# Four graph layers on eight cores: adjacency tile 0 split by VectorE, row sums and degrees moved forward

## The chip, the cores and the metric

The kernel runs on all eight cores of one Trainium2 chip. Each core computes one graph of the batch and nothing passes between cores. The time is the device time of the slowest core, in microseconds (us). TensorE (PE in the profile) multiplies, VectorE (DVE) and ScalarE (ACT) work elementwise and read the accumulators in PSUM, GpSimd (POOL) does powers and issues some DMAs, SyncE (SP) issues the large loads.

## The reference, cut to what matters

Every core has node features x of 1024 nodes by 128 and an adjacency matrix adj of 1024 by 1024. Four residual layers follow one another:

```python
h = relu(layernorm(x)); x = x + L0(h[25 nodes])            # small: 5 groups of the first 25 nodes, two graph convolutions
h = relu(layernorm(x)); x = x + L1(h, adj)                 # adj @ h + eps*h, @ W1 + b1, rmsnorm, silu, @ W2 + b2
h = relu(layernorm(x)); x = x + L2(h, adj)                 # A = D_out^-1/2 adj D_in^-1/2; softplus(xn@W_self + (xn - A xn)@W_neigh)
h = relu(layernorm(x)); x = x + L3(h, adj)                 # relu(D^-1/2 adj D^-1/2 (h @ W.T + b))
```

D_in holds the row sums of adj, its inverse root is needed before layer 2's aggregate can begin.

## The kernel before, in words

The adjacency comes transposed, in eight tiles of 128 rows by 1024 (`raw[:, j, :]`), by SyncE's queue in the order 1 to 7, then 0 (`ORDER`). Tile 0 is last because layer 0 changes the first 25 rows of x, so `h1` of block 0 is known last.

Float32 products take two passes of TensorE. A cheaper exact form splits an operand in a coarse half H (fp32r, rounded) and a fine half L (the rest) and adds three one-pass products, H·H, H·L and L·H (`split_mm`). The coarse half of adj is `adjH` (`split_hi`, ScalarE, which also yields column sums). The fine half `adjL` comes in one of two ways: VectorE subtracts (`split_lo`, the tiles in `LOWS`), or ScalarE writes -H (`negative`) and a DMA of GpSimd's queue adds the raw tile to it (`fine`, the tiles in `FINES`). In layer 1 the tiles in `SPLIT` go through `a1_split`, which also needs both halves of h1 (`h1H` from ScalarE, `h1L` from `h1_low` on VectorE), the others through `a1_tile` in plain float32. Where a plain tile holds the diagonal block, epsilon is added to it (`put_epsilon`, tiles in `SLANT`), for split tiles a product with `epsI` does it (`eps_tile`).

Every engine runs its instructions in the order in which its program has them; semaphores tie the engines together. The order is written by hand and is what the change alters:

- **Start.** TensorE multiplies zeros (`zeros`) to stay busy, then the small layer 0 (`layer0_degrees`, `layer0_biases`, `layer0_gather`, `layer0_hidden`, `layer0_support`, `layer0_spread`) with layer 1's first tiles in between. `turn_columns` and `spread_epsilon` are two small products: they bring the layernorm parameters of layer 2, loaded as rows (`small8`), into columns, and epsilon onto the diagonal.
- **Layer 1, dense part.** Per 128 nodes s: `hidden(s)` (W1), `square` (ScalarE), `weigh` (VectorE), `mean_square_root` (GpSimd), `silu` (ScalarE), `hidden_turn` (transposes), `second` (W2), then VectorE adds into x1 and begins layer 2's norm, whose power is GpSimd's `layer2_norm`. `hidden(s)` waits for `weighted` s-1.
- **Degrees.** VectorE adds the raw tiles up (`add_rows(j)`, seven additions of 128x1024), TensorE sums over the partitions (`row_sums`, a product with ones), VectorE takes them from PSUM (`degrees_in`), GpSimd raises to -1/2 (`degrees`, `dpow`), VectorE multiplies (`scale_of`), and only then can ScalarE scale xn to `v2H` and TensorE begin layer 2's aggregate (`a2_tile`, on the dense part's last turns).

In the trace the line of a helper stands for all its calls: L742 is `put_epsilon`, L714 `add_rows`, L747 `h1_low`, L735 the shift of layer 1's norm, L914 `weigh`, L823 the relu of layer 0's hidden part, L1060 every power of GpSimd, L232, L233 and L235 the three products of `split_mm`, L362 `row_sums`, L371 `hidden_turn`, L381 `second`, L318 `layer0_support`, L334 `turn_columns`. Names lose their numbers, and buffers that share memory show under one name (`h1H` as v2H, `slant` as x).

## Time and profile before

| | us |
|---|---|
| median of 3 runs (97.92 to 100.06) | 99.2 |
| the profiled execution | 99.18 |
| its span, slowest core (core 5) | 97.4 |
| spans of the other cores | 91.6 to 96.2 |
| TensorE busy on core 5 | 85.4 |
| VectorE, ScalarE, GpSimd busy | 64.6, 53.3, 32.8 |

The time is 1.8 us longer than the slowest core's span, and is set by whichever core is last. A busy share is an average over the span, so a stage is read by who waits for whom in it. A row of the timeline has the start, the length, engine, line, operation, out<-in, and in brackets the idle time before it with what ended it. Float32 matmuls stand as two records for each product. Lengths of neighbouring matmuls overlap; the distance between their starts is what each costs.

### The profile page before, as it was taken

The page shows a single profiled execution, that of the slowest core. Times are in us where ns is not written, and L with a number is a line of the kernel's source. Part 1 is how long each engine was busy: PE and PEld are TensorE (multiplying, and loading weights), DVE is VectorE, ACT ScalarE, POOL GpSimd, SP SyncE. Part 2 cuts the span into 40 slices and gives each one's busy share as a digit, 9 for nine tenths or more (in the row PEclk, how much of TensorE's full clock was granted, in tenths as well). Part 3 has the DMA queues.
Part 4 walks back from the last instruction along what each step waited for, and adds up shares of the span by engine and source line. Part 5 has one row for each costly group of instructions (what it writes and reads, how often), then busy time and mean ns, then how long its engine had stood idle before and what let it go on. Part 6 is the DMA issues. An engine that isn't in the chain of part 4 may idle for free.

```text
span 97.4 us, 1534 instructions; the slowest of 8 cores (91.6 to 97.4 us)
## 1 busy us (share of the span) xinstructions
PE 85.4 (88%) x464; PEld 64.4 (66%) x464; DVE 64.6 (66%) x238; ACT 53.3 (55%) x117; POOL 32.8 (34%) x69
## 2 busy tenths in 40 slices
PE   5991999999999998799952999999999969999940
PEld 1330465886657843799832989978888648898920
DVE  4087346159999989974627577878624999930680
ACT  0561709999916946645704566574755273285210
POOL 5017540000019205563487436485600340610000
PEclk9999556999999999999999579999999999999999
DMA  1899999999962999379600660000000000000052
GB/s 19 218 233 336 286 310 338 345 321 266 160 211 18 188 168 202 72 114 205 121 0 0 84 131 0 3 3 0 0 0 7 0 0 0 0 0 0 7 148 68
DMA packets 5264, 11.16 MB, mean 115 GB/s; under 512 B 477, under 2 KB 2789, under 8 KB 5256
## 3 DMA queue, kind: packets, MB, share of 16 engines
q1 hardware_dynamic: 4176, 7.67, 27.3%
q0 software_dynamic: 864, 3.15, 18.3%
q10 hardware_dynamic: 216, 0.25, 1.0%
q8 instruction: 4, 0.07, 0.2%
q14 instruction: 4, 0.03, 0.1%
HBM read 10.54 MB, written 0.52 MB: 114 GB/s over the span
## 4 chain that ended last, share of the span: by engine, by line
PE 74%; DMA 7%; DVE 5%; POOL 4%; ACT 3%; ACTq 2%; issue 2%; POOLq 0%
PE acc L235 9%; PE acc L232 9%; PE acc L233 8%; PE mlp L381 8%; PE acc L255 7%; DMA small<-in_rows 7%; PE acc L252 4%; PE turn L371 3%; PE hid L301 2%; PE turn L240 2%; PE turn L318 2%; PE acc L362 2%; POOL dpow L1060 2%; PE hid L232 1%; PE hid L235 1%
## 5 line engine op out<-in xcount | busy, mean ns | idle before, releaser
L1060 POOL TENSOR_TENSOR rs<-ve,power 128x2 f32<-128x2 f32 (+3 forms) x7 | 5.3, 751 | 28.3 <-DVE ve L728 17.1
L232 PE MATMUL acc<-adjH,v2H 128*128 128x512 f32 x20 | 8.6, 432 | 2.8 <-ACT v2H L561 2.8
L381 PE MATMUL mlp<-weights,sT 128*128 128x128 f32 x64 | 9.5, 297 | 0.0
L381 PEld LDWEIGHTS mlp<-weights,sT 128*128 128x128 f32 x64 | 8.6, 209 | 1.2 <-ACT sT L659 0.9
L659 ACT ACTIVATE sT<-turn 128x512 f32<-128x512 f32 x8 | 4.8, 597 | 8.2 <-PE turn L371 8.2
L240 PE MATMUL turn<-zb 128*128 128x512 bf16 x18 | 7.6, 574 | 1.2 <-DVE zb L750 1.2
L547 ACT ACTIVATE adjH<-raw 128x1024 fp32r<-128x1024 f32 x8 | 8.3, 1041 | 0.0
L235 PE MATMUL acc<-adjH,aggL 128*128 128x256 f32 (+1 forms) x24 | 7.7, 322 | 0.4 <-DVE aggL L1008 0.4
L255 PE MATMUL acc<-raw,h 128*128 128x512 f32 x14 | 8.0, 681 | 0.0
L235 PE MATMUL acc<-adjH,v2L 128*128 128x512 f32 x20 | 7.9, 397 | 0.0
L232 PE MATMUL acc<-adjH,aggH 128*128 128x256 f32 (+1 forms) x24 | 7.9, 329 | 0.0
L233 PE MATMUL acc<-adjL,v2H 128*128 128x512 f32 x20 | 7.8, 392 | 0.0
L555 ACT ACTIVATE h<-x,sh,rs 128x128 f32<-128x128 f32 x8 | 3.4, 487 | 8.0 <-DVE sh L735 8.0
L233 PE MATMUL acc<-adjL,aggH 128*128 128x256 f32 (+1 forms) x24 | 7.7, 320 | 0.0
L714 DVE TENSOR_TENSOR rowsum<-rowsum,raw 128x1024 f32<-128x1024 f32 x6 | 7.3, 1212 | 0.0
L914 DVE TENSOR_TENSOR u<-hid,rows 128x512 f32<-128x512 f32 x8 | 5.4, 687 | 2.5 <-ACT junk L642 2.5
L232 PEld LDWEIGHTS acc<-adjH,v2H 128*128 128x128 f32 x20 | 3.8, 189 | 3.8 <-ACT v2H L561 3.3
L561 ACT ACTIVATE v2H<-xn,sc 128x128 fp32r<-128x128 f32 x8 | 3.2, 403 | 5.4 <-DVE sc L906 3.8
L371 PE MATMUL turn<-ident,u 128*128 128x128 f32 x32 | 5.3, 293 | 0.9 <-ACT u L647 0.9
L552 ACT ACTIVATE adjL<-adjH 128x1024 fp32r<-128x1024 f32 x6 | 6.1, 1041 | 0.0
L647 ACT ACTIVATE u<-u,rrms 128x512 f32<-128x512 f32 x8 | 5.7, 717 | 0.3 <-POOL rrms L1060 0.3
L1102 POOL TENSOR_TENSOR sse<-ss,rms_eps 128x1 f32<-128x1 f32 x8 | 1.7, 216 | 11.9 <-ACT junk L642 11.9
(192 smaller groups left out, 219.7 us busy)
## 6 DMA issues: line engine op xcount, KB each, us to landing
raw<-in_adjT SPq DMA_DIRECT2D x8, 512.0 KB, 13.7
adjL<-in_adjT POOLq DMA_DIRECT2D x6, 512.0 KB, 6.1
w<-in_w SPq DMA_DIRECT2D x2, 640.0 KB, 10.3
out<-w SPq DMA_DIRECT2D x4, 128.0 KB, 1.9
weights<-in_weights SPq DMA_DIRECT2D x1, 448.0 KB, 19.1
rows<-in_rows SPq DMA_DIRECT2D x1, 320.0 KB, 18.1
x<-in_x SPq DMA_DIRECT2D x1, 256.0 KB, 4.5
w<-in_L_gnn_W SPq DMA_DIRECT2D x1, 256.0 KB, 17.7
```

Source lines behind the costliest of these rows:

```text
L232: mm(dst, sH, mH, start=start, stop=False)
L233: mm(dst, sH, mL, start=False, stop=False)
L235: return mm(dst, sL, mH, start=False, stop=stop)
L240: mm(into[:, :], zb[:, 0:P], zb[:, :], start=True, stop=True)
L255: last = mm(acc1[g][:, :], blk(h1, j), half(raw[:, j, :], g), start=j == ORDER[0], stop=j == ORDER[-1])
L371: last = nc.tensor.transpose(blk(turn, h), blk(u[k % 2], h), ident[:, :])
L381: last = mm(mlp[:, 0:D], blk(sT, h), blk(w2, h), start=h == 0, stop=h == KH - 1)
L547: a(adjH[:, j, :], raw[:, j, :], ACT.Copy, accum_out=deg[:, NB + j:NB + j + 1]).then_inc(hi_ready, 1)
L552: a(adjL[:, j, :], adjH[:, j, :].bitcast(F32), ACT.Copy, scale=-1.0).then_inc(negated, 1)
L647: a(u[k % 2][:, :], u[k % 2][:, :], ACT.Silu, scale=rrms[:, k:k + 1]).then_inc(silu_done, 1)
L714: v.tensor_tensor(rowsum[:, :], first, raw[:, j, :], ALU.add).then_inc(summed, 1)
L1060: return gp.tensor_tensor(dst, src, power[0:dst.shape[0], 0:n], ALU.pow)
```

## The change

Tile 0 joins `SPLIT` and `LOWS` and leaves `SLANT` and `FINES`: layer 1 takes it by three fp32r products and one product with `epsI`, VectorE makes its fine half, and a `negative` of ScalarE, a `put_epsilon` of VectorE and a DMA of GpSimd's queue disappear. The row sums no longer add tile 0 in VectorE: TensorE sums `raw` of tile 0 and `rowsum` of the other seven into the same bank. Behind the aggregate's fine half stand the additions of tiles 5, 6 and 7, where those of 7 and 0 stood. The two small products at the start move behind `layer0_hidden`, with VectorE's steps that read them. `degrees_in` moves ahead of the loop over x1, and GpSimd's power with it.

```diff
-SPLIT = [6, 7]
-SLANT = [2, 3, 4, 5, 0]
-LOWS = [6, 7]
-FINES = [1, 2, 3, 0, 4, 5]
+SPLIT = [6, 7, 0]
+SLANT = [2, 3, 4, 5]
+LOWS = [6, 7, 0]
+FINES = [1, 2, 3, 4, 5]
...
             def layer0_support():
                 pe.wait_ge(w20_in, 16)
+                pe.wait_ge(eps_ready, 1)
                 pe.wait_ge(l0_h10, 1)
...
-            def row_sums(g):
-
-                if g == 0:
-                    pe.wait_ge(summed, NB - 1)
-                for k in range(g * HB, (g + 1) * HB):
-                    last = mm(blk(acc2[g], k % HB), blk(rowsum, k), ones[:, :], start=k % HB == 0, stop=k % HB == HB - 1)
-                last.then_inc(rs_mm, 1)
+            def row_sums(part, first, last_part):
+
+                for k in range(NB):
+                    last = mm(blk(acc2[k // HB], k % HB), blk(part, k), ones[:, :], start=first and k % HB == 0,
+                              stop=last_part and k % HB == HB - 1)
+                if last_part:
+                    last.then_inc(rs_mm, 1)
...
-            zeros(10, turn)
+            zeros(8, turn)
             layer0_degrees()
             layer0_biases()
-            zeros(4, turn)
-            turn_columns()
-            spread_epsilon()
-            zeros(3, turn)
+            zeros(9, turn)
             layer0_gather()
             zeros(1, turn)
             a1_tile(1)
             layer0_hidden(range(G0 * C0))
+            turn_columns()
+            spread_epsilon()
+            layer0_support()
             pe.wait_ge(eps_ready, 1)
             eps_tile(ORDER[0])
-            layer0_support()
             a1_tile(2)
...
-            a1_tile(0)
+            a1_split(0)
             hidden(0)
             hidden(1)
-            zeros(4, acc1[0])
+            pe.wait_ge(l0_o, 1)
+            row_sums(raw[:, ORDER[-1], :], True, False)
...
-                if s <= 2:
-                    row_sums(s - 1)
+                if s == 1:
+                    pe.wait_ge(summed, NB - 2)
+                    row_sums(rowsum[:, :], False, True)
...
             relu1(0)
+            h1_high(0)
...
-            dve.wait_ge(eps_mm, 1)
-            v.tensor_copy(cols8[:, :], mlp[:, P:P + NB]).then_inc(cols_done, 1)
-            v.tensor_tensor(epsI[:, :], ident[:, :], mlp[:, 0:P], ALU.mult).then_inc(eps_ready, 1)
...
             v.tensor_scalar(h10[:].rearrange("p i n -> p (i n)"), hid[1][:, 0:G0 * C0 * N0], 0.0, None, ALU.max
                             ).then_inc(l0_h10, 1)
+            dve.wait_ge(eps_mm, 1)
+            v.tensor_copy(cols8[:, :], mlp[:, P:P + NB]).then_inc(cols_done, 1)
+            v.tensor_tensor(epsI[:, :], ident[:, :], mlp[:, 0:P], ALU.mult).then_inc(eps_ready, 1)
             put_epsilon(2)
...
-            negative(0)
...
-            put_epsilon(0)
-            add_rows(5)
+            split_lo(0)
+            h1_low(0)
...
-            add_rows(6)
...
-            add_rows(7)
+            add_rows(5)
+            add_rows(6)
...
-            add_rows(0)
+            add_rows(7)
...
-            weigh(2)
-
...
+            weigh(2)
+            degrees_in()
...
                 if k == 1:
-                    degrees_in()
-                if k == 2:
                     scale_of(slice(0, NB), 1)
...
-            fine(FINES[4])
+            degrees(slice(0, NB), 1)
             for k in range(NB):
...
+                layer2_norm(k)
                 if k == 0:
-                    degrees(slice(0, NB), 1)
-                layer2_norm(k)
-                if k == 1:
-                    fine(FINES[5])
+                    fine(FINES[4])
```

TensorE, from the first zeros to layer 0's support. Before:

```order
1 L240 MATMUL turn<-zb 128x512 x10
2 L278 MATMUL mlp<-in0,a0 25x128
3 L283 MATMUL hid_1<-in0 128x250
4 L240 MATMUL turn<-zb 128x512 x4
5 L334 MATMUL mlp<-ident,small8 128x128
6 L310 MATMUL mlp<-ones,eps1 128x128
7 L240 MATMUL turn<-zb 128x512 x3
8 L290 MATMUL hid_0<-dd,ones 128x125
9 L292 MATMUL hid_0<-mas,h0 128x125
10 L240 MATMUL turn<-zb 128x512
11 L255 MATMUL acc1_0<-raw,h1 128x512
```

The same stretch after:

```order
1 L240 MATMUL turn<-zb 128x512 x8
2 L280 MATMUL mlp<-in0,a0 25x128
3 L285 MATMUL hid_1<-in0 128x250
4 L240 MATMUL turn<-zb 128x512 x9
5 L292 MATMUL hid_0<-dd,ones 128x125
6 L294 MATMUL hid_0<-mas,h0 128x125
7 L240 MATMUL turn<-zb 128x512
8 L255 MATMUL acc1_0<-raw,h1 128x512
9 L255 MATMUL acc1_1<-raw,h1 128x512
10 L303 MATMUL hid_1<-gts,w0 128x125 x10
11 L337 MATMUL mlp<-ident,small8 128x128
12 L312 MATMUL mlp<-ones,eps1 128x128
```

The gather (L290 and L292, now L292 and L294) no longer stands behind the product with `small8`.

VectorE, from the aggregate's fine half to the first blocks of x1. Before:

```order
71 L867 TENSOR_TENSOR aggL<-acc1_0,aggH 128x512
72 L867 TENSOR_TENSOR aggL<-acc1_1,aggH 128x512
73 L714 TENSOR_TENSOR rowsum<-rowsum,raw 128x1024
74 L914 TENSOR_TENSOR u_0<-hid_0,rows 128x512
75 L914 TENSOR_TENSOR u_1<-hid_1,rows 128x512
76 L714 TENSOR_TENSOR rowsum<-rowsum,raw 128x1024
77 L919 TENSOR_TENSOR xb<-x,rows 128x1024
78 L920 TENSOR_TENSOR wsum<-weights 128x128
79 L914 TENSOR_TENSOR u_0<-hid_0,rows 128x512
80 L939 TENSOR_TENSOR x1<-xb,mlp 128x128
```

After:

```order
70 L873 TENSOR_TENSOR aggL<-acc1_1,aggH 128x512
71 L721 TENSOR_TENSOR rowsum<-rowsum,raw 128x1024 x2
72 L921 TENSOR_TENSOR u_0<-hid_0,rows 128x512
73 L921 TENSOR_TENSOR u_1<-hid_1,rows 128x512
74 L721 TENSOR_TENSOR rowsum<-rowsum,raw 128x1024
75 L926 TENSOR_TENSOR xb<-x,rows 128x1024
76 L927 TENSOR_TENSOR wsum<-weights 128x128
77 L921 TENSOR_TENSOR u_0<-hid_0,rows 128x512
78 L931 COPY deg<-acc2_0 128x4
79 L931 COPY deg<-acc2_1 128x4
80 L866 TENSOR_SCALAR dz<-deg 128x8
81 L867 TENSOR_SCALAR dnz<-deg 128x8
```

One addition more stands ahead of the first `weigh` (u_0), and the degrees are read ahead of the first x1.

GpSimd, its steps from the fourth fine half on. Before:

```order
21 L1069 DMA adjL<-in_adjT 128x1024
22 L1102 TENSOR_TENSOR sse<-ss,rms_eps 128x1
23 L1060 TENSOR_TENSOR rrms<-sse,power 128x1
24 L1069 DMA adjL<-in_adjT 128x1024
25 L1102 TENSOR_TENSOR sse<-ss,rms_eps 128x1
26 L1060 TENSOR_TENSOR rrms<-sse,power 128x1
27 L1060 TENSOR_TENSOR dpow<-dsafe,power 128x8
28 L1093 TENSOR_SCALAR va<-mv2a 128x1
```

After:

```order
21 L1075 DMA adjL<-in_adjT 128x1024
22 L1108 TENSOR_TENSOR sse<-ss,rms_eps 128x1
23 L1066 TENSOR_TENSOR rrms<-sse,power 128x1
24 L1066 TENSOR_TENSOR dpow<-dsafe,power 128x8
25 L1108 TENSOR_TENSOR sse<-ss,rms_eps 128x1
26 L1066 TENSOR_TENSOR rrms<-sse,power 128x1
27 L1099 TENSOR_SCALAR va<-mv2a 128x1
```

The degrees' power (`dpow`) now stands ahead of the fourth mean square, and the DMA that stood between two mean squares (row 24 of before) has gone from there: of the six, five are left, the last behind the first norm of layer 2.

## Rows read from the trace of the kernel before

**Rows 1.** The page, busy time and the clock line of 40 slices.

```profile
PE 85.4 (88%) x464; PEld 64.4 (66%) x464; DVE 64.6 (66%) x238; ACT 53.3 (55%) x117; POOL 32.8 (34%) x69
...
PEclk9999556999999999999999579999999999999999
```

**Rows 2.** Spans and granted clock by core.

```profile
core 3: 96.2 us, clock 0.999
...
core 5: 97.4 us, clock 0.947
```

**Rows 3.** Timeline, TensorE, core 5, start: start, length, instructions, idle before.

```profile
9.74 0.79 PE L334 MATMUL mlp<-ident,small 8*128 8x128 f32 x2 [2.05 <-DMA small<-in_rows]
...
19.68 1.91 PE L318 MATMUL turn<-w,h 128*25 128x128 f32 x16 [0.38 <-DVE h L823]
```

**Rows 4.** Timeline, TensorE, core 3, start.

```profile
7.24 1.89 PE L240 MATMUL turn<-zb 128*128 128x512 bf16 x4
...
20.15 1.03 PE L318 MATMUL turn<-w,h 128*25 128x128 f32 x8 [0.38 <-DVE h L823]
```

**Rows 5.** Timeline, VectorE, core 5, start.

```profile
8.71 0.27 DVE L788 TENSOR_TENSOR mas<-ma,di 25x125 f32<-25x125 f32 x1
...
10.60 0.16 DVE L729 TENSOR_SCALAR nm<-mv 128x4 f32<-128x4 f32 x1
13.53 0.29 DVE L795 COPY gsc<-hid 128x125 f32<-128x125 f32 x1 [2.76 <-PE hid L292]
```

**Rows 6.** Timeline, VectorE, core 1, start.

```profile
11.30 0.59 DVE L735 TENSOR_TENSOR sh<-nm,rs 128x4 f32<-128x4 f32 x1 [0.30 <-POOL rs L1060]
...
14.28 0.41 DVE L823 TENSOR_SCALAR h<-hid 128x250 f32<-128x250 f32 x1
```

**Rows 7.** Timeline, TensorE, core 1, start.

```profile
14.84 1.91 PE L318 MATMUL turn<-w,h 128*25 128x128 f32 x16 [1.01 <-DVE h L823]
```

**Rows 8.** Timeline, ScalarE, core 5, tile 0's activations.

```profile
30.16 0.49 ACT L555 ACTIVATE h<-x,sh,rs 128x128 f32<-128x128 f32 x1 [2.90 <-DVE sh L735]
```

**Rows 9.** The chain of waits, end of layer 1's aggregate: start, length, what.

```profile
33.06 0.23 PE acc L235
...
34.60 0.86 PE acc L255 x2
```

**Rows 10.** Timeline, TensorE, core 5, middle.

```profile
37.51 1.04 PE L240 MATMUL acc<-zb 128*128 128x512 bf16 x4
39.46 0.66 PE L371 MATMUL turn<-ident,u 128*128 128x128 f32 x4 [0.91 <-ACT u L647]
...
40.88 1.05 PE L362 MATMUL acc<-ones,rowsum 128*128 128x128 f32 x8
...
49.68 0.39 PE L355 MATMUL hid<-b1R,onesR 128*128 128x512 f32 x1
52.89 0.50 PE L232 MATMUL acc<-adjH,v2H 128*128 128x512 f32 x1 [2.82 <-ACT v2H L561]
...
57.70 0.40 PE L232 MATMUL acc<-adjH,v2H 128*128 128x512 f32 x1
```

**Rows 11.** Timeline, TensorE, core 3, middle.

```profile
53.36 0.50 PE L232 MATMUL acc<-adjH,v2H 128*128 128x512 f32 x1 [2.82 <-ACT v2H L561]
...
56.52 0.40 PE L232 MATMUL acc<-adjH,v2H 128*128 128x512 f32 x1
```

**Rows 12.** Timeline, VectorE, core 5, from the first fine half on.

```profile
28.83 1.22 DVE L703 TENSOR_TENSOR adjL<-raw,adjH 128x1024 fp32r<-128x1024 f32 x1
...
36.74 1.21 DVE L714 TENSOR_TENSOR rowsum<-rowsum,raw 128x1024 f32<-128x1024 f32 x1
...
50.61 0.34 DVE L896 TENSOR_SCALAR xn<-r,mv2b,rs 128x127 f32<-128x127 f32 x1 [2.58 <-POOL rs L1060]
```

**Rows 13.** Timeline, GpSimd, core 5, middle.

```profile
47.69 1.65 POOL L1060 TENSOR_TENSOR dpow<-dsafe,power 128x8 f32<-128x8 f32 x1 [1.70 <-DVE dsafe L863]
...
50.03 0.55 POOL L1060 TENSOR_TENSOR rs<-vb,power 128x1 f32<-128x1 f32 x1
```

More of the change, by code:

```diff
@@ L267, in a1_split @@
                 for g in range(2):
-                    split_mm(acc1[g][:, :], blk(h1H, j), blk(h1L, j), half(adjH[:, j, :], g), half(adjL[:, j, :], g),
-                             False, False, h1_lo, SPLIT.index(j) + 1)
+                    last = split_mm(acc1[g][:, :], blk(h1H, j), blk(h1L, j), half(adjH[:, j, :], g), half(adjL[:, j, :], g),
+                             False, j == ORDER[-1], h1_lo, SPLIT.index(j) + 1)
+                    if j == ORDER[-1]:
+                        last.then_inc(a1_mm, 1)
             def eps_tile(k):
@@ L468, in _ @@
                 a1_tile(j)
-            for j in SPLIT:
+            for j in SPLIT[:2]:
                 a1_split(j)
@@ L611, in _, with h1_high @@
                 relu1(k)
-            for k in SPLIT:
+            def h1_high(k):
                 act.wait_ge(h1_done, ORDER.index(k) + 1)
                 a(blk(h1H, k), blk(h1, k), ACT.Copy).then_inc(h1_hi, 1)
+            for k in SPLIT[:2]:
+                h1_high(k)
             negative(1)
@@ L807, in _ @@
             v.tensor_tensor(b1sign[:, :], ident[:, 0:1], ident[:, 1:2], ALU.subtract)
-            dve.wait_ge(eps_mm, 1)
-            v.tensor_copy(cols8[:, :], mlp[:, P:P + NB]).then_inc(cols_done, 1)
-            v.tensor_tensor(epsI[:, :], ident[:, :], mlp[:, 0:P], ALU.mult).then_inc(eps_ready, 1)
-            dve.wait_ge(cols_done, 1)
-            v.tensor_scalar(fold[:, 0:P - 1], ident[:, 0:P - 1], ident[:, P - 1:P], gam, ALU.subtract, ALU.mult)
-            v.tensor_copy(fold[:, P - 1:P], bet).then_inc(fold_done, 1)
-            v.tensor_copy(wfold[:, 2 * D:2 * D + 1], ident[:, P - 1:P])
             dve.wait_ge(l0_exp, 1)
@@ L819, in _ @@
             v.scalar_tensor_tensor(cw[:, :], fex[:, :], fsum[:, 1:2], member, ALU.mult, ALU.mult)
-            for k in SPLIT:
+            for k in SPLIT[:2]:
                 h1_low(k)
@@ L824, in _ @@
                             ).then_inc(l0_h10, 1)
+            dve.wait_ge(eps_mm, 1)
+            v.tensor_copy(cols8[:, :], mlp[:, P:P + NB]).then_inc(cols_done, 1)
+            v.tensor_tensor(epsI[:, :], ident[:, :], mlp[:, 0:P], ALU.mult).then_inc(eps_ready, 1)
             put_epsilon(2)
+            dve.wait_ge(cols_done, 1)
+            v.tensor_scalar(fold[:, 0:P - 1], ident[:, 0:P - 1], ident[:, P - 1:P], gam, ALU.subtract, ALU.mult)
+            v.tensor_copy(fold[:, P - 1:P], bet).then_inc(fold_done, 1)
+            v.tensor_copy(wfold[:, 2 * D:2 * D + 1], ident[:, P - 1:P])
             add_rows(2)
@@ L917, in _ @@
             weigh(1)
-            add_rows(0)
+            add_rows(7)
             v.tensor_tensor(by_block(xb[:, :]), by_block(x[:, :]), over(b2bc, NB), ALU.add).then_inc(xb_done, 1)
             v.tensor_tensor(wsum[:, :], wself, wneigh, ALU.add).then_inc(wsum_done, 1)
-            weigh(2)
             def degrees_in():
-                dve.wait_ge(rs_mm, 2)
+                dve.wait_ge(rs_mm, 1)
                 for g in range(2):
```

## The prediction

> **What bounds the kernel now.** I read the page first: TensorE is busy for 85.4 of 97.4 us, and no other engine for more than 64.6 [rows 1]. So time can only come from TensorE's holes, from work taken off it, and from stretches at its lower clock. The clock line shows two such stretches, in slices 5 to 7 (about 10 to 17 us) and in slices 23 and 24 (within 54 to 58 us) [rows 1]. The cores differ, so I read the start of three of them. On core 5, the slowest [rows 2], TensorE stands 2.05 us before the product with `small8`, whose rows come by a DMA; the gather (two small products) stands behind it in the queue and releases VectorE only at 13.53 [rows 3, 5]. Its operands were there long before: VectorE wrote the last one from 8.71 to 8.98 [rows 5]. VectorE then waits 2.76 us for the gather [rows 5]. Layer 0's support starts at 19.68 on core 5, at 20.15 on core 3 and at 14.84 on core 1, where no clock was lost [rows 3, 4, 7]. On core 3 four zero products at 7.24 took 1.89 us together; the four at 37.51 on core 5 took 1.04 [rows 4, 10]. So core 3 was at the 1.2 GHz level there, although the engine had hardly paused.
>
> In the middle one wait stands out: layer 2's first aggregate product stands 2.82 us, on every core I opened [rows 10, 11]. Going back from it: it needs `v2H`, that needs xn and the degrees' scale; VectorE waited 2.58 us for GpSimd's norm power at 50.03, which was queued behind the degrees' power, 1.65 us from 47.69, which itself began 1.70 us late, on the degrees [rows 12, 13]. This hole, the start and the two clock stretches are what the change can touch.
>
> **The start.** With eight zeros in place of ten, `layer0_degrees` can start when its operand is there, some 0.6 us earlier on cores 3 and 5; the chain to the gather's operands gains about 0.3, an estimate, since VectorE had other work until then. Gather: at about 8.8, against some 12.3 now (13.53 less the gather's own 1.2 us at that clock). Nine zeros cover the way there, 2.1 to 2.3 us at 2.4 GHz by the 1.04 us of four [rows 10]. VectorE is free for `gsc` at 10.76 less 0.3 [rows 5], so it copies at about 10.5 instead of 13.53. From here core 1 is the model, since its VectorE never waited for the gather: its LATE shift came at 11.30 (on GpSimd's power), its h10 at 14.28 and the support at 14.84 [rows 6, 7]. Core 5's inputs are a third of a us behind core 1's, so without the new wait it gets to 15.1. The new wait for `eps_ready` adds a little: after h10 (0.35 us) VectorE still copies the columns and makes `epsI`, some 0.3 us. I take 15.3 on core 5. Gain: 19.68 - 15.3 = 4.4 us. On core 1 itself the same step costs about 0.2 us.
>
> Core 3 is the unfavourable one. If its first zeros all run at the lower level, 17 of them and two small products last to about 10.5; the gather follows, VectorE has gts at 12.05, the LATE activations and their fine halves take it to about 14.7, hidden products end at 15.3 if the clock is up by then, h10 at 15.7, `epsI` at 16.3. Gain: 20.15 - 16.35 = 3.8 us. The row for the condition: TensorE now has dense zeros from about 6.7 to 10.5, where before it had 1.89 us of them, a pause and four small products. The operations of VectorE and ScalarE in this stretch are the same as before; the making of `fold` (some 0.3 us) moves in front of layer 0's copies, which wait for the support's products in any case.
>
> The Trainium skill, "TensorE: Matmul & The Clock Gate", section "What's actually happening", says that the clock gate sets one of two clocks by how busy the engine has lately been. By that rule the denser zeros raise core 3's clock; by core 3's row at 7.24 they may not, since it was busy and slow. Going by the row alone the start gains nothing there; that is rival B.
>
> **Layer 1's aggregate.** One more product with `epsI` stays on the path, 0.2 us. Tile 0 in plain float32 cost a piece of 0.86 us for its last part [rows 9] and about the double in all, 1.73; split it is six products of 0.23 [rows 9] and one of 0.2 for epsilon, 1.6. Gain 0.1, which goes again because ScalarE's coarse half of the first accumulator starts 0.17 nearer to the end. I count zero. What the split newly waits for is covered: relu of block 0 ends at 30.65 [rows 8], its coarse half at 31; VectorE does three subtractions of 1.2 from 28.83 [rows 12] and `h1_low` at 32.5, and TensorE wants them at about 34. VectorE's list here loses two additions and a `put_epsilon` and gains a subtraction and `h1_low`, 1.1 us less. If that cover were gone, each us late would be one on the path. The DMA and `negative` that disappear hid behind other work: no gain.
>
> **The row sums.** Four zero products (about 1 us) become sixteen passes. Eight of them step 0.89 [rows 10], so 1.78; they start at 37.51 and end at 39.3, before the transposes at 39.46 [rows 10]. Nothing. The second half costs 1.78 where 0.89 and 0.89 stood: nothing over both turns.
>
> **The additions.** Behind the aggregate stand two additions (2.28 us from 36.74) where one stood [rows 12]. The first `weigh` comes 1.14 later; before, it ended about 0.1 ahead of what released silu. So the first transposes come 1.0 us later, at 40.5: a cost of 1.0, behind 37.51 to 39.3 of cover. The third addition ends at 41.4, half a us before TensorE asks for it.
>
> **The degrees.** Row sums end about 43.7; VectorE reads them (0.6 us) just before x1(0), which comes at 44.65 and is not held up. GpSimd's power then runs from 44.5 to 46.1, ahead of the fourth mean square, which needs a product that ends near 46. The first norm is bound by x1(1): xn about 49.1, `v2H` about 50.3. TensorE's own work from the first transposes to `a2_tile(0, 0)` was without a hole from 39.46 to about 49.91 [rows 10], 10.45 us, and is the same sum now: from 40.5 it ends at 50.95. So the wait vanishes, with 0.6 us to spare, and the product starts at 50.95 instead of 52.89: gain 1.94 with the 1.0 us already paid. What is late next is the fine half `v2L`, due about 51.3 for 51.4: nothing, or 0.2.
>
> **The clock behind it.** On core 5 the step from this product to the next tile's is 57.70 - 52.89 = 4.81 us, on core 3 it is 3.16 [rows 10, 11]. The 1.65 between them is the lower clock, only on cores that lost it. Without the wait it should stay up: the idle time left is about 1.2 us before the first transposes, against 0.91 before, which kept the clock [rows 10].
>
> **The sum.** Core 5: 97.4 - 4.4 + 0.2 - 1.9 - 1.65 = 89.6. Core 3: 96.2 - 3.8 + 0.2 - 1.9 = 90.7. The fastest core, with 91.6, pays 0.2 to 0.4 and gains 1.9: about 90.0, or less where it had lost its clock in the middle. The cores come together and the slowest is about 90.7, or 89.7 where none starts like core 3. The profiled execution is 1.8 above its span and at the median of the runs (99.18 to 99.2), so 91.5 to 92.5. Forecast: **92.0 us**.
>
> **Rivals.** *B: the start stays slow.* For it: core 3's zeros. The gather's chain then runs at 1.2 GHz throughout: tile 1 in 3.4 us and the hidden products in 4.5, and the support stands at about 20.5, as before. Only the middle is gained: 96.2 + 0.6 - 1.9 = 94.9, 96.7 in time. Against it: core 5 and core 1 had the higher clock at first even with the sparser queue (the clock line stands at 9 for the first slices [rows 1]). Chance 0.08.
>
> *C: the wait moves.* The first transposes come 1.0 us late, and x1(0), the fourth mean square or xn stands behind the degrees; `v2H` comes at 53 as before and the clock falls again. Time: 97.4 - 4.2 + about 1 = 94.2, 96.0. Against it: 0.6 us of spare time in my sum; for it, four engines hand over in turn, and each handover is only estimated. A half of it, 1 us, is as likely and lies in my range. Chance 0.08.
>
> *D: slower.* The place is the dense part's start: 1.2 us idle, then float32 passes with ones. If they cost the clock there and it did not come back before the dense part ends, TensorE's 20 us would take 40, and 92 becomes over 110. It decides from a loss of 9.4 us against my sum, that is some 9 us of work at half speed. Against it: the same place kept its clock with 0.91 us idle, and after 2.82 us idle the loss was 1.65 us in all. Chance 0.03.
>
> *E: the change does not do what it says*, because TensorE's start is bound by the operands and not by the queue: core 1 gains nothing there now. If some core is as slow for another reason (late x), it stays near 15.5 + its delay; time about 94. Chance 0.06.
>
> **How the numbers follow.** My forecast and its neighbourhood, 0.75 (90.6 to 93.5); B 0.08, C 0.08, E 0.06, D 0.03. The range of 8 in 10 takes in E and a half C: 90.3 to 95.5; the low end is what is left if every core is near 88.5. About 2% is what a measurement of this kernel tells from no change: under 97.2 is faster. That holds for all but D and the worse part of B and C: 0.91 faster, 0.05 the same, 0.04 slower.
>
> **What would show it.** In the changed profile: gather at about 8.8 on cores at full clock; support at 15 to 16.4 on all cores; the spans of the cores within 1.5 us of one another; no wait of over 0.5 us before `a2_tile(0, 0)`; the first transposes 1.0 us later after the aggregate's end; `dpow` over before the fourth mean square. I am wrong if the support starts past 17 on the slowest core, or if the product with `v2H` still stands over 1 us.

## The result and the profile after

| | us |
|---|---|
| before, median of 4 runs (97.92 to 100.06) | 99.19 |
| changed, median of 4 runs (92.96 to 96.00) | 94.48 |
| forecast (range 90.3 to 95.5) | 92.0 |

The kernel is faster: the ratio is 0.938, with an interval of 0.934 to 0.942. The four runs lie in two pairs, 92.96 and 93.14 against 95.83 and 96.00; ratios and intervals, here and below, leave such slower runs out, while the medians take all. The profiled execution, 95.83, shows what parts the pairs: its core 0 is late by itself, and the other seven spans lie at 89.7 to 91.4. A core of this kind is called a late core below. It belongs to this kernel's start and is followed up there. Time less slowest span is 1.8 again.

The page of the changed kernel, busy time and clock line, against [rows 1]:

```profile
PE 86.2 (92%) x478; PEld 65.1 (69%) x478; DVE 64.6 (69%) x238; ACT 53.1 (56%) x117; POOL 33.0 (35%) x68
...
PEclk9999999999999999999999999999999999999999
```

The clock line has no 5 left. It is that of core 0, and it does not show that this core ran its start at half pace (rows below). Of the cores, core 0 is the slowest, and core 5 stands for the usual one:

```profile
core 0: 94.0 us, clock 1.000
...
core 5: 90.5 us, clock 1.000
```

TensorE's start on core 5 answers to [rows 3]. The product with `small` and the one with `eps` now stand behind the hidden products, the gather (L292) starts at 9.77, the support at 15.88. L285 is the product for layer 0's biases:

```profile
5.26 1.20 PE L285 MATMUL hid<-in 10*128 10x250 f32 x2
6.39 3.45 PE L240 MATMUL turn<-zb 128*128 128x512 bf16 x9
9.77 0.48 PE L292 MATMUL hid<-dd,ones 25*128 25x125 f32 x2
...
14.67 0.48 PE L337 MATMUL mlp<-ident,small 8*128 8x128 f32 x2
...
15.88 1.91 PE L321 MATMUL turn<-w,h 128*25 128x128 f32 x16 [0.50 <-DVE epsI L827]
```

The same on core 0. Nine zeros took 4.02 us where they took 3.45 on core 5, and tile 1 took 3.62 for its four records, which are two products:

```profile
6.87 4.02 PE L240 MATMUL turn<-zb 128*128 128x512 bf16 x9
10.82 0.79 PE L292 MATMUL hid<-dd,ones 25*128 25x125 f32 x2
...
12.37 3.62 PE L255 MATMUL acc<-raw,h 128*128 128x512 f32 x4
...
19.48 1.69 PE L321 MATMUL turn<-w,h 128*25 128x128 f32 x14 [0.50 <-DVE epsI L827]
```

And on core 3, where the product for the biases was already faster (0.70 us for 1.20) and the nine took 2.12, but the hidden products then stood on a load:

```profile
5.48 0.70 PE L285 MATMUL hid<-in 10*128 10x250 f32 x2
6.11 2.12 PE L240 MATMUL turn<-zb 128*128 128x512 bf16 x9
8.72 0.48 PE L292 MATMUL hid<-dd,ones 25*128 25x125 f32 x2 [0.49 <-DVE dd L794]
...
12.65 2.50 PE L303 MATMUL hid<-gts,w 128*128 128x125 f32 x20 [0.85 <-DMA w<-in_w]
```

In the middle, on core 5 (against [rows 10]), the first transposes wait 1.05 us, and the product with `v2H` comes at 47.45 with no idle time in front of it. The second tile's comes at 50.51, and its third product, which needs `v2L`, at 51.15; at the usual distance of two products, 0.47, it would be 50.98:

```profile
34.00 1.95 PE L363 MATMUL acc<-ones,raw 128*128 128x128 f32 x16
37.00 0.66 PE L374 MATMUL turn<-ident,u 128*128 128x128 f32 x4 [1.05 <-ACT u L654]
...
38.42 1.95 PE L363 MATMUL acc<-ones,rowsum 128*128 128x128 f32 x16
...
47.45 0.40 PE L232 MATMUL acc<-adjH,v2H 128*128 128x512 f32 x1
...
50.51 0.40 PE L232 MATMUL acc<-adjH,v2H 128*128 128x512 f32 x1
...
51.15 0.50 PE L235 MATMUL acc<-adjH,v2L 128*128 128x512 f32 x1
```

GpSimd on core 5, against [rows 13]: the degrees' power is over before the fourth mean square at 43.60. Its first power, of the mean square, at 34.40 took 1.57 us, the next 0.55.

```profile
34.40 1.57 POOL L1066 TENSOR_TENSOR rrms<-sse,power 128x1 f32<-128x1 f32 x1
...
36.20 0.55 POOL L1066 TENSOR_TENSOR rrms<-sse,power 128x1 f32<-128x1 f32 x1
...
41.12 1.65 POOL L1066 TENSOR_TENSOR dpow<-dsafe,power 128x8 f32<-128x8 f32 x1 [0.73 <-DVE dsafe L869]
43.60 0.19 POOL L1108 TENSOR_TENSOR sse<-ss,rms_eps 128x1 f32<-128x1 f32 x1 [0.82 <-ACT junk L649]
```

VectorE on core 5, against [rows 12]: two additions beside that power, then the `weigh`; and later the copy of `wfold` in front of `v2L`. The last line is ScalarE's silu, which waited for the `weigh`.

```profile
33.06 2.48 DVE L721 TENSOR_TENSOR rowsum<-rowsum,raw 128x1024 f32<-128x1024 f32 x2
35.45 1.28 DVE L921 TENSOR_TENSOR u<-hid,rows 128x512 f32<-128x512 f32 x2
...
50.42 0.41 DVE L960 COPY wfold<-acc 128x256 f32<-128x256 f32 x1
50.75 0.34 DVE L908 SCALAR_TENSOR_TENSOR v2L<-xn,sc,v2H 128x128 fp32r<-128x128 f32 x1
```

```profile
36.23 0.72 ACT L654 ACTIVATE u<-u,rrms 128x512 f32<-128x512 f32 x1 [1.34 <-DVE u L921]
```

Put in stages, with the support's start as the joint (core 5 and core 3, before and after): the support came from 19.68 to 15.88 and from 20.15 to 16.28; from there to the end of the span it took 77.7 and 76.05, and now 74.5 to 74.8 on every core. Nearly all the scatter that is left lies ahead of the support: 15.13 to 16.74 on seven cores, 19.48 on core 0.

### The profile page after: what moved, and what is told of

It reads as the page before. It is cut to its first block, busy times and chain, and to the rows that moved or that the text cites. A ratio compares the mean times of both kernels' runs of the same rounds, so it can differ in the third digit from the quotient of the medians.

```text
span 94.0 us, 1561 instructions; the slowest of 8 cores (89.7 to 94.0 us)
## 1 busy us (share of the span) xinstructions
PE 86.2 (92%) x478; PEld 65.1 (69%) x478; DVE 64.6 (69%) x238; ACT 53.1 (56%) x117; POOL 33.0 (35%) x68
## 4 chain that ended last, share of the span: by engine, by line
PE 82%; DVE 6%; DMA 4%; issue 3%; ACT 2%; DVEq 0%; ACTq 0%
PE acc L235 10%; PE acc L232 9%; PE acc L233 9%; PE mlp L384 8%; PE acc L255 7%; PE turn L240 5%; DMA in<-in_in 4%; PE turn L374 4%; PE acc L252 3%; PE hid L303 3%; PE turn L321 2%; PE acc L363 2%; PE hid L235 1%; PE hid L358 1%; PE hid L232 1%
## 5 line engine op out<-in xcount | busy, mean ns | idle before, releaser
L232 PE MATMUL acc<-adjH,v2H 128*128 128x512 f32 x22 | 9.4, 427 | 0.0
L240 PE MATMUL turn<-zb 128*128 128x512 bf16 x18 | 8.2, 628 | 1.2 <-DVE zb L757 1.2
L235 PE MATMUL acc<-adjH,v2L 128*128 128x512 f32 x22 | 8.8, 398 | 0.0
L384 PE MATMUL mlp<-weights,sT 128*128 128x128 f32 x64 | 8.7, 279 | 0.0
L233 PE MATMUL acc<-adjL,v2H 128*128 128x512 f32 x22 | 8.6, 391 | 0.0
L384 PEld LDWEIGHTS mlp<-weights,sT 128*128 128x128 f32 x64 | 7.8, 191 | 1.1 <-ACT sT L666 0.9
L240 PEld LDWEIGHTS turn<-zb 128*128 128x128 bf16 x18 | 2.3, 138 | 5.6 <-issue 4.5
L721 DVE TENSOR_TENSOR rowsum<-rowsum,raw 128x1024 f32<-128x1024 f32 x5 | 6.1, 1213 | 0.0
L1066 POOL TENSOR_TENSOR rrms<-sse,power 128x1 f32<-128x1 f32 x8 | 5.4, 678 | 0.6
L649 ACT ACTIVATE junk<-hid 128x512 bf16<-128x512 f32 x8 | 4.7, 588 | 1.1 <-PE hid L358 1.1
## 6 DMA issues: line engine op xcount, KB each, us to landing
weights<-in_weights SPq DMA_DIRECT2D x1, 448.0 KB, 19.6
```

What stands on the lines that cost most here:

```text
L232: mm(dst, sH, mH, start=start, stop=False)
L233: mm(dst, sH, mL, start=False, stop=False)
L235: return mm(dst, sL, mH, start=False, stop=stop)
L240: mm(into[:, :], zb[:, 0:P], zb[:, :], start=True, stop=True)
L384: last = mm(mlp[:, 0:D], blk(sT, h), blk(w2, h), start=h == 0, stop=h == KH - 1)
L721: v.tensor_tensor(rowsum[:, :], first, raw[:, j, :], ALU.add).then_inc(summed, 1)
```

## The experiments

**The middle alone.** Theory: start and middle are separate gains.

```diff
-                pe.wait_ge(eps_ready, 1)
...
-            zeros(8, turn)
+            zeros(10, turn)
             layer0_degrees()
             layer0_biases()
-            zeros(9, turn)
+            zeros(4, turn)
+            turn_columns()
+            spread_epsilon()
+            zeros(3, turn)
             layer0_gather()
             zeros(1, turn)
             a1_tile(1)
             layer0_hidden(range(G0 * C0))
-            turn_columns()
-            spread_epsilon()
-            layer0_support()
             pe.wait_ge(eps_ready, 1)
             eps_tile(ORDER[0])
+            layer0_support()
...
```

VectorE's steps on the two small products go back with them.

> The changed kernel with the start put back as it was (ten, four and three zero products, the columns' and epsilon's products ahead of the gather, VectorE's steps on them ahead of its low halves). My theory, in two independent parts: from layer 0's support to the end every core needs 74.6 us as in the changed kernel (before: 76.0, or 77.7 where the clock fell after the wait), while the support starts unevenly between 14.8 and 20.2 us as before. Time 95 to 96.5, between the two kernels. The wait of 2.82 us before the first product of layer 2 is gone. Rival, the start carries the gain: time 98 or more. Rival, the middle carries all: 93.

Measured: 96.72 (95.89 to 97.36, 4 runs) against 99.14 (11 runs of before in this series), ratio 0.971 (0.956 to 0.986), so a gain, though not certainly one of 2%. The time lies just above the 95 to 96.5 that I expected. Support at 14.96 to 21.18, 74.4 us from it to the end on all cores, no wait in front of the product with `v2H`. So the middle's part is independent of how late it begins, and the old start spreads the cores.

**The start alone.** The old kernel with the changed kernel's order up to the support.

```diff
-            zeros(10, turn)
+            zeros(8, turn)
             layer0_degrees()
             layer0_biases()
-            zeros(4, turn)
-            turn_columns()
-            spread_epsilon()
-            zeros(3, turn)
+            zeros(9, turn)
             layer0_gather()
...
```

The rest of the edit is the one above, the other way round.

> The kernel before with the new start alone. My theory: support at 15 to 17 us on most cores, as late as 19.5 on one whose first zeros stay at the lower clock; the wait of 2.82 us in the middle is still there, and on some cores the lower clock behind it, so 76 to 77.7 us from the support on. Time 95 to 97. The parts of this run and of the middle alone add up to the whole within 1 us. Rival, the middle carries all: 99.

Measured: 98.20 (96.80 to 99.37, 4 runs) against 99.14. In the profiled execution, 96.80, the support stood at 14.96 to 17.30 on all cores, as meant, and the slowest span was 95.0 where it was 97.4. The runs at 99.11 and 99.37 have each a single late core, at 97.3 and 97.6, about 2 to 3 us behind the next; less the 77.9 below, their supports would stand near 19.5, an estimate. The timeline of TensorE on core 5 shows the old wait in its full length:

```profile
49.94 0.79 PE L232 MATMUL acc<-adjH,v2H 128*128 128x512 f32 x1 [2.82 <-ACT v2H L561]
```

Behind it seven of the eight cores had the lower clock (77.7 to 78.2 us from support to end, against 76.4 on core 2, which kept it). Before, four of eight had it. By the medians the parts gave 2.4 and 0.9 us alone and 4.7 together. But the 0.9 is that of runs with a late core in two of four: the other two, 96.80 and 97.29, gained 2.3 and 1.9, and the whole change gained 6.1 in its runs without one (99.19 to 93.05). Either way the sum falls short by more than the 1 us that I had expected, and 98.20 is outside the 95 to 97. The clock lost on three more cores takes some 1.5 us from each of them; how much of the shortfall that is, no run separates.

**Fewer zeros.** Are the nine zeros too long for the gap on slow cores (theory Q: the gather is late because of them), or do they buy the clock (theory C)?

```diff
-            zeros(9, turn)
+            zeros(4, turn)
```

> The changed kernel with four zero products ahead of the gather instead of nine. Theory Q (queue): on the cores where the nine take 3.5 to 4 us they only stand in the gather's way; with four the gather starts at 8.3 to 8.8 on every core and the support at 15 to 15.7; time 92.0 or less. Theory C (clock): the nine buy the higher clock; with four some cores stay at the lower one through layer 1's first tile (four products in 3.4 us instead of 1.9) and their support starts at 17 to 20, time 94 or more.

Measured: 94.54 (94.43 to 94.63, 4 runs), ratio 0.952 (0.945 to 0.960). The median is that of the changed kernel, 94.48, but its runs without a late core are 1.4 to 1.6 faster, and here no core was late in any run. The gather came early, at 8.2 to 8.5, on all cores. But then tile 1 took 3.2 to 3.8 us on all eight, and the support came at 16.67 to 18.01. TensorE on core 0:

```profile
6.38 1.89 PE L240 MATMUL turn<-zb 128*128 128x512 bf16 x4
8.25 0.78 PE L292 MATMUL hid<-dd,ones 25*128 25x125 f32 x2
...
9.79 3.62 PE L255 MATMUL acc<-raw,h 128*128 128x512 f32 x4
...
16.90 1.91 PE L321 MATMUL turn<-w,h 128*25 128x128 f32 x16 [0.50 <-DVE epsI L827]
```

The same on core 2, one of three on which the four zeros ran at the full pace:

```profile
5.95 1.04 PE L240 MATMUL turn<-zb 128*128 128x512 bf16 x4
8.53 0.78 PE L292 MATMUL hid<-dd,ones 25*128 25x125 f32 x2 [1.55 <-DVE dd L794]
...
10.08 3.62 PE L255 MATMUL acc<-raw,h 128*128 128x512 f32 x4
```

There the clock was up and fell in the 1.55 us before the gather's operand came; its granted clock was 0.50 from 8.5 to 13.7. So the zeros do two things: they give the slow cores time to rise, and they cover the gap on the fast ones.

Both kernels pay for the clock: with four zeros every core pays 1.3 to 1.9 us in tile 1; with nine, four of the eight paid 1.3 to 1.9 in the zeros, and core 0, still at the lower pace after them, paid again in tile 1. C is right.

**More zeros.**

```diff
-            zeros(9, turn)
+            zeros(12, turn)
```

> The changed kernel with twelve zero products ahead of the gather instead of nine. Theory C (zeros buy the clock): three more give the core that was left at the lower clock time to rise, so no core starts layer 1's first tile slow, all supports lie between 15.5 and 18, and the runs at 96 disappear; the other cores pay 0.2 to 1.3 us, time 93.5 to 94.5 in every run. Rival: whether a core rises is not decided by three more zeros; runs at 96 to 97 are as frequent as in the changed kernel, and the time is only later by the zeros.

Measured: 93.89 (93.19 to 94.78, 5 runs), ratio 0.955 (0.946 to 0.964), support at 14.91 to 16.76. Three of the five runs lie outside the 93.5 to 94.5 that I expected, by 0.2 to 0.3. In the same series **the changed kernel again**, unedited:

> The changed kernel once more, on the chip of the next two. All theories: 93 to 93.5 in runs in which every core is at the higher clock by layer 1's first tile, 95.5 to 96 in runs in which one core is not (its support at 19 to 19.5 us against 15 to 17).

It gave 93.08 (92.93 to 95.55, 5 runs) against 99.03 (9 runs), ratio 0.943 (0.937 to 0.949), support at 14.86 to 16.63 in its profile. So 94.48 and 93.08 are the same kernel: its time is 92.9 to 93.3 where no core is late, and 2.6 to 3 more where one is. Three zeros more, alone, cost 0.8 us of the median.

**One addition in the gap.** VectorE idles before the aggregate's coarse half comes; the fifth tile's addition can stand there instead of between the aggregate and the first `weigh`.

```diff
             v.tensor_tensor(w1L[:, :], w1[:, :], w1H[:, :].bitcast(F32), ALU.subtract).then_inc(w_ready, 1)
+            add_rows(5)
...
                 v.tensor_tensor(half(aggL, g), acc1[g][:, :], half(aggH, g).bitcast(F32), ALU.subtract).then_inc(agg_lo, 1)
-            add_rows(5)
             add_rows(6)
```

> The changed kernel with the addition of tile 5 put ahead of the aggregate's fine half, where VectorE stood idle for 1.67 us. My theory: the first weigh, which waited behind two additions, comes 1.1 us earlier, silu and the first transposes 1.0 us earlier after the aggregate, and nothing else is late, so every core gains 1.0: time 92.0 against 93.05 for the changed kernel. Rival: GpSimd's power (1.57 us beside the additions, 0.57 before) or the second row sums' wait for the additions takes its place: gain 0 to 0.4.

Measured: 94.21 (91.82 to 95.81, 6 runs), ratio 0.925 (0.913 to 0.938). From the first hidden product to the first transposes 4.0 us instead of 5.23, no idle time, and on seven cores 73.4 to 73.6 us from support to end instead of 74.6. On core 2, VectorE and then GpSimd:

```profile
33.13 1.22 DVE L721 TENSOR_TENSOR rowsum<-rowsum,raw 128x1024 f32<-128x1024 f32 x1
34.27 1.40 DVE L921 TENSOR_TENSOR u<-hid,rows 128x512 f32<-128x512 f32 x2
```

```profile
34.48 0.57 POOL L1066 TENSOR_TENSOR rrms<-sse,power 128x1 f32<-128x1 f32 x1
```

The `weigh` begins 1.14 us behind the addition's start instead of 2.39 behind that of the two (33.06 to 35.45), 1.25 earlier; GpSimd's power was at 0.57 again instead of 1.57, since it did not begin beside one. In the changed kernel the power ended at 35.97 and the first `weigh` at about 36.14, and ScalarE's silu began at 36.23: each of the two alone would have held it to within 0.3 us of that. The saving is 1.2 us wherever it can be read (best runs 91.82 and 91.89 against 92.96 and 93.14), though the late cores hide it in the median.

The late core of this profile, core 1, is of another kind than core 0 of the changed kernel. Its nine zeros took 2.12 us and its tile 1 1.98; then it stood 1.86 us on a load, and behind that its granted clock fell, to 0.50 between 17.3 and 19:

```profile
14.05 3.38 PE L303 MATMUL hid<-gts,w 128*128 128x125 f32 x20 [1.86 <-DMA w<-in_w]
...
19.07 3.47 PE L321 MATMUL turn<-w,h 128*25 128x128 f32 x16 [0.50 <-issue]
```

**Degrees late.** `degrees_in`, `scale_of` and the power back to their old places, all else as changed: rival C in its pure form.

```diff
-            degrees_in()
...
                 if k == 1:
+                    degrees_in()
+                if k == 2:
                     scale_of(slice(0, NB), 1)
...
-            degrees(slice(0, NB), 1)
...
+                if k == 0:
+                    degrees(slice(0, NB), 1)
```

> The changed kernel with the row sums as they are but the reading of the degrees and their power back at their old places (read in the second turn over x1, the power behind the fourth mean square). My theory: the order of VectorE and GpSimd is what removed the wait, not the earlier row sums; xn comes at 48.3 instead of 46.1 on core 5's scale and the scale after it, so a wait of 2.5 to 3 us stands again before the first product of layer 2, the lower clock returns on some cores, and time is 96 to 97.5. Rival: the earlier row sums alone are enough, the wait stays under 0.5 us and time at 93 to 94.5.

Measured: 98.22 (97.86 to 100.04, 4 runs) against 98.75 (11 runs). On core 5, TensorE and GpSimd:

```profile
51.58 0.50 PE L232 MATMUL acc<-adjH,v2H 128*128 128x512 f32 x1 [2.97 <-ACT v2H L565]
```

```profile
46.38 1.65 POOL L1067 TENSOR_TENSOR dpow<-dsafe,power 128x8 f32<-128x8 f32 x1 [0.97 <-DVE dsafe L869]
...
48.73 0.55 POOL L1067 TENSOR_TENSOR rs<-vb,power 128x1 f32<-128x1 f32 x1
```

The wait is back with 2.97 us, and every core had the lower clock behind it: 25.3 to 25.5 us from this product to the first one with `nbT` (L421), against 24.1. Wait and clock together take 4.5 us, from 74.6 to 79.1, so undoing this one step gives back nearly all that the change brought; the 1.06 us by which the two additions delay the transposes are still paid here. I expected 96 to 97.5; it was more.

**Tile 0 plain.** The split of tile 0 undone (float32 and the DMA for its fine half again).

```diff
-SPLIT = [6, 7, 0]
-SLANT = [2, 3, 4, 5]
-LOWS = [6, 7, 0]
-FINES = [1, 2, 3, 4, 5]
+SPLIT = [6, 7]
+SLANT = [2, 3, 4, 5, 0]
+LOWS = [6, 7]
+FINES = [1, 2, 3, 0, 4, 5]
...
-            a1_split(0)
+            a1_tile(0)
...
```

> The changed kernel with tile 0 of layer 1 back in plain float32, its fine half by the DMA of GpSimd's queue, and everything else as changed. My theory: the split of tile 0 is worth 0.1 of 1.6 us on TensorE and its vector work is covered, so from the support to the aggregate's end every core takes 15.9 us give or take 0.2, and the time is that of the changed kernel, 93 (94.5 with its slowest core). Rival: VectorE's or GpSimd's queue, 1 us fuller or emptier, matters: a change of over 0.7 us.

Measured: 95.95 (94.09 to 96.08, 4 runs); three of the four runs have a late core at 94.2 or 94.3. From support to end it took 74.76 us (74.71 to 74.82), 0.13 more. So the split that gives the change its name is worth about 0.1 us, and the DMA was hidden.

**Epsilon early.** `epsI` holds the support up by 0.50 us and its two small products by 0.65. Here both stand ahead of the hidden products.

```diff
             a1_tile(1)
-            layer0_hidden(range(G0 * C0))
             turn_columns()
             spread_epsilon()
-            layer0_support()
+            layer0_hidden(range(G0 * C0))
             pe.wait_ge(eps_ready, 1)
             eps_tile(ORDER[0])
+            layer0_support()
...
```

VectorE's copy of the columns and its `epsI` move ahead of its low halves.

> The changed kernel with the two small products ahead of layer 0's hidden products, VectorE's epsilon steps ahead of its low halves, and the product with epsI ahead of the support. My theory: the wait of 0.50 us before the support, for epsI, becomes one of some 0.4 for h10, and the product with epsI (0.2 us) goes out of the way: 15.66 us from the support to the first hidden product instead of 15.89; cores whose hidden products wait for a DMA gain up to 0.6 more; time 0.2 to 0.8 less than the changed kernel. Rival: TensorE's queue is the bound throughout the start and nothing but the 0.2 is gained.

Measured: 95.83 (93.19 to 95.90, 5 runs), no gain: the run without a late core, 93.19, is where the changed kernel stands. From tile 1 to the support 5.55 us on core 7, against 5.25 in the changed kernel on core 5; what followed was 0.2 shorter. The two products cost the same before the hidden products as they do behind. The two late cores of this profile, 0 and 1, are again of the kind that waits for a load: their nine zeros took 2.12 us. On core 1, granted clock 0.50 from 12.0 on, through the hidden products:

```profile
10.71 2.66 PE L255 MATMUL acc<-raw,h 128*128 128x512 f32 x4 [1.52 <-DMA raw<-in_adjT]
...
14.45 4.52 PE L303 MATMUL hid<-gts,w 128*128 128x125 f32 x20
```

Both edits together:

> The addition in the gap and the early epsilon together. My theory: the two gains add up, 1.2 and 0.2 to 0.8 us on every core, 73.2 us from the support to the end; time 91.3 to 92.8, the fastest of all. Rival: the start's spread between cores (3 to 4 us) hides the second gain.

Measured: 93.19 (91.85 to 94.89, 6 runs), ratio 0.932 (0.925 to 0.939); its undisturbed runs, 91.85 to 92.05, are those of the addition alone, 91.82 and 91.89.

**The addition in the gap and twelve zeros.**

```diff
-            zeros(9, turn)
+            zeros(12, turn)
...
+            add_rows(5)
...
-            add_rows(5)
```

> Twelve zero products and the addition of tile 5 in VectorE's gap. Theory C: 92.3 to 93.3 in every run, a lower median than the addition in the gap alone had (94.2), since the spread is gone. Rival: 1.2 us below the twelve zeros alone, with the same spread as there.

Measured: 92.56 (92.40 to 92.60, 5 runs), ratio 0.937 (0.933 to 0.942) against 99.03. It has the lowest median of all and, with the four zeros, the least scatter (0.2 us), and is 0.5 us under the changed kernel's 93.08 in the same series. Its best run, 92.40, is 0.6 behind that of the addition alone, 91.82. Core 2 shows the price, twelve zeros for the most part at the lower pace, and what they buy, tile 1 at the higher:

```profile
6.46 4.60 PE L240 MATMUL turn<-zb 128*128 128x512 bf16 x12
...
11.85 1.88 PE L255 MATMUL acc<-raw,h 128*128 128x512 f32 x4
```

Over these runs: with nine zeros (the changed kernel twice, the addition in the gap) 7 of 15 lay 1.8 us or more above their kernel's fastest; with twelve, none did (two of 10 lay 1.5 to 1.6 above), and no span passed 93.0, where late cores reach 94.2. But the seven mix two kinds: in the three of the changed kernel the late core has a mean granted clock of 1.00, as core 0 above, in two of the addition in the gap it has 0.99, and in the other two 0.96 and 0.95; the 0.96 is the core above that waited for a load, which more zeros need not cure. So it is suggested, not shown, that twelve zeros make the late core rarer. Which core is late changes from run to run (core 0, cores 0 and 3, core 6 in the three such runs of the changed kernel), and no run made one late on purpose.

## Why the prediction was right, and where it was not

The time fell by 4.7 us where 7.2 was forecast; it lies in the range, and the verdict is the one that had 0.91. That 94.48 lies in it is in part luck: it is the middle between two pairs of runs, of which the upper, 95.83 and 96.00, lies above 95.5. And the prediction's own sign of being wrong occurred: the support started past 17 on the slowest core. The mechanism forecast for the middle held; that of the start held on four cores of eight.

**Middle: right.** "The wait vanishes": first transposes to `v2H` took 37.00 to 47.45, the 10.45 us of the sum, with no idle time. The power ran 4.1 us behind the first transposes (4.0 by the sum) and before the fourth mean square. The transposes came 1.06 us later (5.23 for 4.17 from the first hidden product), for 1.0; the size was right, the reason only half of it: GpSimd's power, slowed from 0.57 to 1.57 us, was late by as much, and the prediction did not have that. **Epsilon's product:** 0.28 for 0.2. **`v2L`, "nothing, or 0.2":** 0.17, behind the copy at 50.42. **Clock behind:** the lower clock is gone on all cores. From this product to the first with `nbT` it takes 24.10 us for 25.54, 1.44: 1.65 for the clock (core 3, which had kept it, took 23.89 before) less most of that 0.17. Core 5 from support to end: 3.10 us by measurement, 3.35 by the sum; core 3 1.43, for 1.7. **Row sums and split:** nothing and 0.13, where nothing and 0.1, given back again, stood in the sum. In the words on float32 ahead of the prediction, "two passes" are two records: one of 512 columns steps 0.43 us where an fp32r product steps 0.23 (tile 1, four records in 1.72 us, 10.63 to 12.35). So a plain product costs 0.86 and three split ones 0.69, and that is why the split is the cheaper form; with two passes of 0.23 it would be the dearer.

**Start: the mis-sized term.** The step that failed is "nine zeros cover the way there, 2.1 to 2.3 us". They took 2.12 us on cores 2, 3, 6 and 7 only; on core 5 3.45, on cores 0, 1 and 4 4.02. I had sized them with a row from the middle of the kernel, at 2.4 GHz. In the kernel before, core 5's second zeros did have that pace, but its first ten did not, though the clock line stands at 9 there:

```profile
1.18 4.45 PE L240 MATMUL turn<-zb 128*128 128x512 bf16 x10 [1.18 <-DVE zb L750]
...
6.65 1.04 PE L240 MATMUL turn<-zb 128*128 128x512 bf16 x4
```

So the pace rose between the first zeros and the second. In the changed kernel it had risen by then on cores 2, 3, 6 and 7 (the product for the biases took 0.70 to 0.83 us) and not on the others (1.20). The change also took two zeros away in front of that place, and the prediction gave that only a gain. Over all profiles with eight zeros ahead of the biases 42 of 88 cores began the second zeros at the lower pace, with ten (before and the middle alone) 4 of 16. That the two missing zeros are the reason is not shown: no run had ten in front and nine behind.

So the gather came at 9.8 to 10.8 on those four instead of 8.8, and the support on core 5 at 15.88 instead of 15.3 (0.50 of it the wait for `epsI`, which I had put at 0.3, while its products stood in TensorE's queue too). The gain on core 5 was 3.8, not 4.4. On the "unfavourable" core the assumption was that the clock is up by the hidden products; on core 0 it was not up even in tile 1 (3.62 us for 1.88), and the support came at 19.48 instead of 16.35. That is the most of rival B, on one core of eight; only the hidden products (2.57 us) had the higher clock. Core 3, for which the 16.35 was worked out, had it at 16.28, by luck: its zeros were fast and a load held it instead. By the rule that the prediction weighed against it (the Trainium skill, "TensorE: Matmul & The Clock Gate", section "What's actually happening": the clock follows how busy the engine has lately been) the denser zeros should raise the clock; on cores 1, 4 and 5 the pace did rise in the nine zeros or right behind them (tile 1 took 1.88), on core 0 only with the hidden products.

In numbers: without a late core the slowest span was 91.4 (core 4: support at 16.74, 74.66 behind it), against the 90.7 of the sum (16.35 and 74.35); the 0.7 are 0.4 of the start and 0.3 of the middle. With the 1.8 that makes 93.2, and the runs gave 92.96 and 93.14. The late core adds 2.7 to 3.0 in every second run of the first series, and the median of the four stands between.

**"Spans within 1.5 us of one another"** missed: 1.7 over seven cores, 4.3 with core 0. **Rival E** was there in small: core 3's hidden products waited 0.85 us for `w`, core 6's tile 1 1.26 us for its raw tile, and both had the support at 16.2 to 16.3 where core 2, without such a wait, had it at 15.13; they stayed ahead of the cores with slow zeros. In two other kernels it was there in full: a wait of 1.86 us for `w`, or of 1.3 to 1.5 for the raw tile, and the clock lost behind it brought the support to 19.1 to 19.6 and the time to 95.8. **Rival C** is what the run with the degrees late gives; **D** did not happen, the clock held through 1.05 us of idle time before the transposes.

What stays open is what makes a core keep the lower pace through nine dense zeros and tile 1, whether ten zeros in front would prevent it, and why it is another core from run to run.

## What to carry to other kernels

A wait in the middle of a dense stretch can cost twice, its own length and the clock behind it (2.8 to 3.0 us and 1.4 to 1.7 here, the latter on four to eight cores), so remove it first; an earlier start moves such a wait forward and does not shorten it. Size filler products by the pace that the stretch has on the worst core, read on several cores, and count what the following real work costs at either pace. Where one core is late, look at its own rows before naming a cause: spans of 94.0 came here from slow zeros and from waits for a load. Work without a deadline (row sums) belongs in gaps of its engine, not between an accumulator and the step that the next engine waits for: moving one addition there gave 1.2 us more.

## What the runs showed of the hardware

- The same nine zeros took 2.12, 3.45 or 4.02 us, by core (0.24 to 0.45 us for 512 columns). The granted clock of these stretches reads 1.00 on all of them, also on core 0, where every product had double the length up to 16 us. With four zeros core 0's tile 1 took 3.62 us at a reading of 1.00 and core 2's took the same 3.62 at 0.50, so the two paces are those of 2.4 and 1.2 GHz; a pace that had not yet risen was not seen in the clock line, one that had risen and fallen was. At the start the pace is read from the lengths.
- Waits of much the same length kept or lost the clock: 1.05 us before the first transposes kept it on every core, 1.26 us before tile 1 kept it on core 6 of the changed kernel (tile 1 1.98 us, granted 1.00), 1.00 us there lost it on core 5 of the addition in the gap (2.80 us, granted 0.50 from 12 us on), 2.82 us before `v2H` lost it on four cores of eight.
- GpSimd's first mean-square power, of 128x1, took 1.56 to 1.57 us on every core where it began while VectorE's additions of 128x1024 (two operands in SBUF) ran, and 0.57 in before, in the start alone and in the three kernels with an addition in the gap; the later ones took 0.55 to 0.56. One that ran before an addition began was not slowed: in before on core 5 it took 0.55 from 38.89, across an addition's start at 39.07. The Trainium skill, "GPSIMD Engine Reference", section "Specifications", has the SBUF interfaces shared with VectorE and contended by VectorE's instructions with two SBUF inputs; the trace agrees. On core 5 the power began at 34.40 and ended at 35.97, about 0.5 behind the end of the additions (the next VectorE row begins at 35.45): it reads as 1.0 us of standing and 0.57 of work. The starts agree with that: the second power began 1.80 us behind the first, and 0.81 behind it in before.
